# Reordering the start and the end of an attention loop: v's projection behind the first scores, normalisation behind the last maxima

## The diff under test

- The first half of v is projected behind the first two stacks and the second behind the fifth scores; ScalarE takes both out of PSUM in place of VectorE, without bv, which GpSimd adds to the core's x instead. The stacks are built in another order, the last of them behind the first shifted scores, and the third parts of k all come from VectorE.
- `rows_of_max` and `set_bias` come at the head of the third step of a unit (the fourth for units 1 and 15, whose rows come later), before that step's shifted scores. Weighing starts one step later.
- All eight o stay in `o_sb`. The first group's normalisation, its norms (with the root steps, which move from GpSimd to VectorE) and its rows follow the last maximum; VectorE takes the rows out of PSUM. The copy of an o comes one step later.
- The weights g of the experts go on the rows (`rT_high`, `rT_low`, one kind for shared and one for routed experts) and no longer on W1; GpSimd has four steps for an expert instead of five.
- Many waits of VectorE's small steps sit on the instruction (`held`) in place of ahead of it; these lines are left out of the diff.

```diff
@@ -54,17 +54,19 @@
 LEAD = 8
 ROWS_AT = 2
-WEIGH_AT = STEPS + 1
+WEIGH_AT = STEPS + 2
+COPY_AT = (WEIGH_AT + 2 * STEPS - 1) % STEPS
 PROBS_RING = 3
 VCOLS = P // HEADS
 LAST_STEP = STEPS * UNITS - 1
+FIRST_LATE = LAST_STEP - STEPS * 2 + 1
+WEIGHED_LATE = (50, 50, 50, 52, 54, 56, 57, 58, 60)
 TURNS = ((0, QUADS // GROUPS), (QUADS // GROUPS, QUADS - 1), (QUADS - 1, QUADS))
-TURN_STEPS = (STEPS * (PAIRS + 1) + 3, LAST_STEP - 2)
-O_AT = TURN_STEPS[0] + LEAD
-ROWS_STEP, SCORES_STEP = LAST_STEP + 2 - LEAD, LAST_STEP + 5 - LEAD
 SLOTS = 2
 EXP_BANKS = 3
@@ -85,11 +87,13 @@
-BUILD_ORDER = ((0, 0), (0, 1), (1, 0), (0, 2), (1, 1), (1, 2), (2, 0), (2, 1), (2, 2))
-BUILD_BANKS = (7, 3, 7, 4, 5, 7, 4, 5, 7)
+BUILD_ORDER = ((0, 0), (0, 1), (0, 2), (1, 0), (1, 1), (1, 2), (2, 0), (2, 1), (2, 2))
+BUILD_BANKS = (7, 3, 4, 7, 5, 4, 7, 5, 7)
 FIRST_KEYS = BUILD_ORDER.index((0, 1))
-BUILD_BEHIND = {1: 2, 2: 1, 3: 2, 4: 1, 5: 1}
+BUILD_BEHIND = {1: 2, 2: 1, 3: 2, 5: 1}
+V_BEHIND, V_AFTER = 4, 6
 FILLED = 6
...
-WARM_FIRST, WARM_TURNED, WARM_STACKS, WARM_STEP = 14, 2, 2, 2
+WARM_FIRST, WARM_TURNED, WARM_STEP = 14, 2, 2
@@ -144,24 +148,23 @@
     if s > LAST_STEP + 1:
         return TILES * QUADS
-    if s > STEPS * (UNITS - 1) + 1:
-        return TILES * (QUADS - 1) + 2 * (s - STEPS * (UNITS - 1) - 1)
-    behind = max(0, s - WEIGH_AT)
-    return min(behind + max(0, s - STEPS * (UNITS - 2) - 1), TILES * (QUADS - 1))
-def max_item(s):
-    return s if s <= O_AT else s + 1
+    if s >= FIRST_LATE:
+        return WEIGHED_LATE[s - FIRST_LATE]
+    return max(0, s - WEIGH_AT)
+def rows_at(u):
+    return ROWS_AT + (u in (1, UNITS - 1))
 def rows_item(u):
-    return 0 if u == 0 else CHUNKS * (u - 1) + 2 * ROWS_AT + 2 + u
+    return 0 if u == 0 else CHUNKS * (u - 1) + 2 * rows_at(u) + u
 def exp_item(m):
     u, j = divmod(m, CHUNKS)
-    return m + 1 + u + (1 if j > 2 * ROWS_AT + 1 and u + 1 < UNITS else 0)
+    return m + 1 + u + (1 if u + 1 < UNITS and j >= 2 * rows_at(u + 1) else 0)
 ROWS_BY_ITEM = {rows_item(u): u for u in range(UNITS)}
...
-        outs = sb("outs", [P, OWN, D], F32)
+        outs = y_all
...
-        turned_o = (max_slot[(O_AT + 1) % SLOTS], max_slot[1 - max_item(LAST_STEP) % SLOTS], misc)
-        rows_place, scores_place = ((max_slot[max_item(LAST_STEP) % SLOTS][:, i, :], misc) for i in range(2))
+        turned_o = (max_slot[1 - LAST_STEP % SLOTS], max_slot[1 - LAST_STEP % SLOTS], misc)
+        rows_place, scores_place = ((max_slot[LAST_STEP % SLOTS][:, i, :], misc) for i in range(2))
         gates_place = (exp_ring[(exp_item(CHUNKS * UNITS - 1) + 1) % EXP_BANKS], misc)
         build_bank = lambda j: bank[BUILD_BANKS[j]]
-        up_ps, y_ps = bank[0:4], bank[4:7]
+        v_bank = (bank[5], bank[6])
+        up_ps, y_ps = bank[2:4] + bank[0:2], bank[4:7]
...
-        FIRST_NORMS = 6
-        ROOT_STEPS = 4 * ROUNDS + 4
-        ROOTS_OF_UNIT = {12: range(0, 8), 13: range(8, ROOT_STEPS)}
-        NORM_STEPS = (0, FIRST_NORMS - 2)
+        NORM_STEPS = (0, NORM_PARTS - 4)
         ROUTE_STEPS = (0, GATE_STEPS[0])
-        W_STEPS = 5
+        W_STEPS = 4
         W_EARLY = 4
         CLEAR_AT = 11
-        W_OF_UNIT = {0: 2, 1: 3, 2: 3, 3: 3, **{u: 4 for u in (*range(4, 11), 14)}, 15: 7}
+        W_OF_UNIT = {0: 2, **{u: 3 for u in range(1, 13)}, 13: 2}
@@ -509,13 +509,16 @@
                         last = G.tensor_scalar(to, rows.to_broadcast([P, *to.shape[1:]]), 1.0, 1.0, ALU.mult, ALU.mult)
             last.then_inc(pick_ready, 1)
-            pool.wait_ge(part1_done, 3)
-            second = slice(HALF, T)
-            G.tensor_tensor(k_parts[:, 2, second], rest[:, 2, :], k_parts[:, 1, second], ALU.subtract).then_inc(second_ready, 1)
+            pool.wait_ge(parts_ready, 3)
             G.memset(ks[:, FILLED:, :].bitcast(F32), TWO_ONES).then_inc(ks_filled, 1)
             G.memset(mparts[:, :, :, :].bitcast(F32), 0.0).then_inc(mparts_zeroed, 1)
             G.memset(vst[:, :, :, DH:DH + 1], 1.0).then_inc(vst_padded, 1)
+            pool.wait_ge(xn_dve, 1)
+            pool.wait_ge(xn_act, 1)
+            pool.wait_ge(consts_in, 16)
+            own = x_res[:, 0:OWN, :]
+            G.tensor_tensor(own, own, matrix("bv").unsqueeze(1).to_broadcast([P, OWN, D]), ALU.add).then_inc(bv_added, 1)
             def clear_later():
...
-                weight = column("g", 0 if e < E_SHARED else 1)
                 raw, high, low = (w[:, e, :] for w in (w1_raw, w1_high, w1_low))
                 raw2, high2, low2 = (w[:, e, :, :] for w in (w2_raw, w2_high, w2_low))
                 if i == 0:
                     pool.wait_ge(w_in[e], 32)
                 after(pool, w_split, n)
                 if i == 0:
-                    last = G.tensor_scalar(high, raw, weight, 1.0, ALU.mult, ALU.mult)
+                    last = G.tensor_scalar(high, raw, 1.0, 1.0, ALU.mult, ALU.mult)
                 elif i == 1:
-                    last = G.tensor_scalar(raw, raw, weight, 1.0, ALU.mult, ALU.mult)
...
-            def root_step(i):
...
-                for i in ROOTS_OF_UNIT.get(u, ()):
-                    root_step(i)
@@ -666,8 +633,8 @@
             ln_apply(1)
             part0(1)
             part1(0)
+            A(loaded[:, 1:2], zeros[:, 0:1], ACT.Exp)
             part1(1)
-            A(loaded[:, 1:2], zeros[:, 0:1], ACT.Exp)
             part0(2)
             def keep_build(n):
@@ -680,10 +647,19 @@
                 else:
                     A(ks[:, p, (i - 1) * HALF:i * HALF], src, ACT.Identity, bias=column("fill")).then_inc(built, 1)
+            def take_v(i):
+                act.wait_ge(v_full, i + 1)
+                nc.scalar.copy(vst[:, 4 * i:4 * i + 4, :, 0:DH], v_bank[i][:, :].rearrange("p (t h d) -> p t h d", h=H, d=DH)
+                               ).then_inc(v_ready, 1)
             keep_build(0)
             part1(2)
-            for n in range(FIRST_KEYS + 1, BUILT * BUILDS):
+            take_v(0)
+            for n in range(FIRST_KEYS + 1, BUILT * BUILDS - 1):
                 keep_build(n)
+                if n == V_AFTER:
+                    take_v(1)
             def set_bias(u):
@@ -692,19 +668,17 @@
                      mrows_full, u + 1).then_inc(bias_set, 1)
             def copy_o(m):
-                j = m % (QUADS // GROUPS)
-                if j == 0:
-                    after(act, t_full, min(m, 1))
-                held(nc.scalar.copy(o_sb[:, j, :], o_ps[:, 0:QUERIES]), pv_done, TILES * (m + 1)).then_inc(o_copied, 1)
-            def take_rows(g):
-                act.wait_ge(rt_full, g + 1)
-                after(act, rT_split, g)
-                after(act, score_full, g)
-                nc.scalar.copy(rT[:, :], rows_place[g][:, 0:QUERIES]).then_inc(rT_ready, 1)
-                act.wait_ge(rT_ready, g + 1)
-                nc.scalar.copy(rT_high[:, g * QUERIES:(g + 1) * QUERIES], rT[:, :]).then_inc(high_ready, 1)
+                held(nc.scalar.copy(o_sb[:, m, :], o_ps[:, 0:QUERIES]), pv_done, TILES * (m + 1)).then_inc(o_copied, 1)
+            def take_rows():
+                act.wait_ge(rt_full, 2)
+                act.wait_ge(rT_split, 2)
+                act.wait_ge(score_full, 1)
+                nc.scalar.copy(rT[:, :], rows_place[1][:, 0:QUERIES]).then_inc(rT_ready, 1)
+                act.wait_ge(rT_ready, 2)
+                for i in range(2):
+                    A(rT_high[:, i, QUERIES:SHARE], rT[:, :], ACT.Identity, scale=column("g", i)).then_inc(high_ready, 1)
             def curve_scores(g):
                 act.wait_ge(route_step, ROUTE_STEPS[g] + 1)
@@ -718,21 +692,20 @@
             set_bias(0)
             for u in range(UNITS):
                 for d in range(STEPS):
+                    if u + 1 < UNITS and d == rows_at(u + 1):
+                        set_bias(u + 1)
                     for a in range(2):
                         m = CHUNKS * u + 2 * d + a
                         held(A(probs[:, u % PROBS_RING, 2 * d + a, :], exp_bank(m), ACT.Exp, scale=SCALE),
                              s2_full, m + 1).then_inc(exp_done, 1)
-                    if d == 0 and u % 2 == 1 and 1 < u < UNITS - 1:
+                    if (u, d) == (0, 0):
+                        keep_build(BUILT * BUILDS - 1)
+                    if u == UNITS - 1 and d == 0:
+                        copy_o(QUADS - 2)
+                    elif u % 2 == 1 and 1 < u < UNITS - 1 and d == COPY_AT:
                         copy_o(u // 2 - 1)
-                    elif d == ROWS_AT and u + 1 < UNITS:
-                        set_bias(u + 1)
-                    if (u, d) == (UNITS - 2, 3):
-                        copy_o(QUADS - 2)
-                    if STEPS * u + d == ROWS_STEP:
-                        take_rows(0)
-                    elif STEPS * u + d == SCORES_STEP:
-                        curve_scores(0)
+            curve_scores(0)
             for n, (e, lo, size) in enumerate(FFN):
                 for k in range(HCH + 1):
...
-            def take_v(i):
```

(170 more changed lines are left out.)

97 lines of the change are left out of this document (30 added, 67 removed).

## The computation

```python
mu, var = x.mean(-1), x.var(-1)                     # x: 4 x 1024 x 128, float32
x = x + attention(layernorm(layernorm(x)) ...)      # 16 heads of 8, softmax over all 1024 keys
    # inner layernorm without weights, then (xn * ln_g + ln_b) @ Wq + bq, and so for k and v
u = layernorm(x)                                    # no weights
h_s = sum over 2 shared experts of  gelu(rms(u) * g_shared @ W1 + b1) @ W2 + b2      # 128 -> 512 -> 128
scores = sigmoid(u @ centroids)                     # 8 routed experts, top 2
gk = top2(scores) / scores.sum(-1)
h_r = sum over the top 2 of  gk * (gelu(rms(u) * g_routed @ W1 + b1) @ W2 + b2)
out = x + u + h_s + h_r
```

## The kernel as it stood

| | |
|---|---|
| median of 2 runs | 183.18 us (183.13 to 183.22) |
| profiled execution | 184.78 us, span 183.0 us on core 7 |
| spans of all cores | 179.7 to 183.0 us |
| busy on core 7 | PE 168.1, DVE 151.3, ACT 142.2, POOL 88.1 us |
| granted clock of PE, cores 0, 1, 3 and 7 | 0.981 to 0.990 |
| the same, cores 2, 4, 5 and 6 | 0.998 to 1.000 |
| copies of v on DVE | 0.68 and 0.69 us |
| one maximum on DVE | 1.22 us, 4 in a row 4.61 us |
| first exponential, first up | 31.17 and 115.89 us |

### One profiled run, no edit

One profiled execution on the slowest core, in us unless ns is written; L12 is line 12 of the kernel. 1 busy time (PEld: TensorE's weight loads), 2 busy tenths in 40 slices (PEclk: granted clock), 3 DMA queues, 4 the chain that ended last, 5 costly groups with the idle time before them and its releaser, 6 DMA issues.

```text
span 183.0 us, 4299 instructions; the slowest of 8 cores (179.7 to 183.0 us)
## 1 busy us (share of the span) xinstructions
PE 168.1 (92%) x1475; PEld 97.4 (53%) x1475; DVE 151.3 (83%) x289; ACT 142.2 (78%) x308; POOL 88.1 (48%) x192
## 2 busy tenths in 40 slices
PE   5597778999999999999899989999999999999991
PEld 2245322333333333343233434689998988889980
DVE  6657599999999999999999816379996996598993
ACT  5528356899999999978899984899769799967860
POOL 7400414687788888884246886011054320055420
PEclk9969999999999999999999996999999999999999
DMA  4790371334990000000000000033000003300011
GB/s 114 200 312 31 90 215 41 100 106 112 311 328 26 0 4 0 4 0 5 0 0 5 0 4 2 0 128 107 0 4 2 0 0 114 122 0 0 0 34 30
DMA packets 8958, 11.67 MB, mean 64 GB/s; under 512 B 712, under 2 KB 5288, under 8 KB 8936
## 3 DMA queue, kind: packets, MB, share of 16 engines
q1 hardware_dynamic: 8936, 11.39, 20.6%
HBM read 9.63 MB, written 1.75 MB: 62 GB/s over the span
## 4 chain that ended last, share of the span: by engine, by line
PE 64%; DVE 16%; ACT 8%; issue 7%; DMA 2%; POOL 1%; POOLq 0%; DVEq 0%; ACTq 0%
PE bank L1249 16%; PE bank L1229 9%; PE slot L1201 5%; DVE halfmax L859 5%; ACT probs L724 5%; PE slot L1308 4%; PE bank L1365 4%; PE slot L1316 4%; PE slot L1315 4%; PE bank L1368 3%; PE bank L1367 3%; DMA x_res<-x 2%; DVE hid_low L1037 2%; PE bank L1261 2%; PE slot L1139 1%
## 5 line engine op out<-in xcount | busy, mean ns | idle before, releaser
L724 ACT ACTIVATE probs<-bank 128x512 f32<-128x512 f32 x128 | 69.5, 597 | 10.2 <-PE bank L1229 6.6
L859 DVE TENSOR_REDUCE halfmax<-slot 128x2 f32<-128x1024 f32 x64 | 75.1, 1218 | 2.2 <-PE slot L1201 1.9
L1037 DVE TENSOR_TENSOR hid_low<-hid,hid_high 128x256 fp32r<-128x256 f32 (+1 forms) x68 | 37.0, 568 | 10.2 <-ACT hid_high L748 9.5
L1249 PE MATMUL bank<-probs,vst 128*32 128x256 f32 x512 | 40.1, 395 | 1.1 <-ACT o_sb L698 1.0
L743 ACT ACTIVATE hid<-slot,given 128x256 f32<-128x256 f32 (+1 forms) x68 | 31.9, 512 | 6.1 <-PE slot L1316 6.1
L1229 PE MATMUL bank<-qs,ks 64*128 64x256 bf16 x256 | 27.6, 277 | 1.2 <-ACT qs L691 0.6
L1201 PE MATMUL slot<-ks,qs 64*128 64x512 bf16 x128 | 25.3, 378 | 2.8 <-DVE halfmax L859 1.7
L611 POOL TENSOR_TENSOR acc<-acc,gated 128x256 f32<-128x256 f32 (+1 forms) x11 | 11.1, 1006 | 28.3 <-DVE gated L1061 28.3
L748 ACT CAST hid_high<-hid 128x256 fp32r<-128x256 f32 (+1 forms) x55 | 23.3, 457 | 0.0
L1229 PEld LDWEIGHTS bank<-qs,ks 64*128 64x128 bf16 x256 | 8.7, 94 | 27.2 <-ACT probs L724 19.0
L1365 PE MATMUL bank<-hid_high,w_high 128*128 128x256 f32 (+1 forms) x68 | 21.2, 312 | 0.6 <-DVE hid_low L1037 0.6
(11 more groups left out here) (169 smaller groups left out, 244.1 us busy)
## 6 DMA issues: line engine op xcount, KB each, us to landing
w_raw<-w SPq DMA_DIRECT2D x20, 256.0 KB, 6.9
gate_in<-gates_scr SPq DMA_DIRECT2D x2, 640.0 KB, 5.0
ks<-k_scr SPq DMA_DIRECT2D x10, 96.0 KB
gate_in<-gates_scr SPq DMA_DIRECT2D x2, 384.0 KB, 5.2
x_res<-x SPq DMA_DIRECT2D x2, 256.0 KB, 4.1
k_scr<-k_parts SPq DMA_DIRECT2D x1, 480.0 KB, 3.5
qs<-q_scr SPq DMA_DIRECT2D x10, 48.0 KB
k_scr<-k_parts SPq DMA_DIRECT2D x1, 320.0 KB, 4.2
```

Source lines behind the costliest of these rows:

```text
L724: held(A(probs[:, u % PROBS_RING, 2 * d + a, :], exp_bank(m), ACT.Exp, scale=SCALE), s2_full, m + 1).then_inc(exp_done, 1)
L859: held(V.tensor_reduce(halfmax[:, u % 2, :, tile, half], max_slot[max_item(s) % SLOTS][:, :, :], AX.X, ALU.max), s1_full, 2 * (s + 1)).the ...
L1037: ins = V.tensor_tensor(hid_low[:, n % 2, k, 0:size], hid[:, n % 2, k, 0:size], hid_high[:, n % 2, k, 0:size].bitcast(F32), ALU.subtract)
L1249: last = mm(o_ps[VCOLS * h:VCOLS * (h + 1), 0:QUERIES], vst[:, c, head, :], probs[:, u % PROBS_RING, c // 2 * 2 + a, at], start=(c == 0), ...
```

## Measured

The kernel now needs 2.5% less time.

The kernel after takes 178.33 us (median of 11 runs), the kernel before beside it 183.3 us (10 runs): ratio 0.9747, 95% interval 0.9715 to 0.9778, 5.0 us or 2.5% faster. The forecast was 176.5 us, in a range of 173.3 to 180.0. The profiled execution took 178.27 us, with spans of 176.1 to 176.7 us. So the measured time is 1.6 us above the slowest core's span (1.8 us in the kernel before: 184.78 against 183.0).

The account below looks back on a forecast made before the run. The prediction took three engines at once to pace the attention loop. Last maximum near 97.6 us, 13.8 us to up(1) near 111.4, and 63.5 us of expert part gave 174.9; with 1.6 us for a clock dip 176.5 us, range 173.3 to 180.0.

Parts of the forecast that it names:

- The middle normalisation off VectorE: Attention loop, unit 12: taking the normalisation of half of o off VectorE there saves 2.5 us.
- Weighing a step later, rows and o copy moved: Attention loop: fewer waits for the o copy and the shifted rows, worth 1.8 us over 13 units.
- the pace of 4.83: Attention loop: a unit takes perhaps 4.83 us after the change, against 4.98 us between units 0 and 11 before.
- The new start: Head up to unit 0's end: v projections, spare matmuls and VectorE's two v copies leave the path, saving 2.2 us.
- 97.6 us for the last maximum: End of the attention loop: the last maximum ends near 97.6 us instead of 104.2.
- 13.8 us to the up matmuls: Tail: up(1) starts some 13.8 us after the maxima, near 111.4 us; before it took 15.3 us on core 7.
- the forecast 174.9 us: Whole kernel before the clock allowance: up(1) near 111.4 us, then an expert part of 63.5 us.
- core 7's 3.3 us of lower clock: Old tail: 3.3 of core 7's 15.3 us were its lower clock, so the tail loses 1.8 us against an undisturbed core.
- the first up 9 us behind the last maximum: Tail: normalisation, root steps, turning, scaling and splitting of rows run in series, some 9 us to the first up.
- the expert part as unchanged: Expert part: it keeps its 63.5 us after up(1).
- The serial root steps: Tail, rival: root steps and gates idle TensorE 5 us or more, clock falls, loop stays at 4.97; about 184 us.
- The clock term: Around 105 to 115 us: 1.6 us added for a clock dip on the slowest core, as half the cores had one.

## Review

### Why the prediction was right, and which of its steps were off

The main cause of the measured 5.0 us (183.3 to 178.3) is that the attention loop ends its maxima 4.9 us sooner (97.63 us instead of 102.51, on a core at full clock). Behind them 1.6 us is lost up to the first matmul back from the hidden layer (first down), 0.3 us is won back in the expert part, and 0.2 us is lost behind the last store, so that such a core's span falls by 3.4 us (3.6 by the medians of the fastest cores, 179.7 to 176.1). The slowest core gains another 1.2 us, as its clock no longer drops, and 0.2 us is in the distance from its span to the time. The part at the maxima splits in three, each measured by a kernel of its own. These kernels completed unit 0 at the same time as cores 3 and 4 of the new kernel (23.54 us, core 2 at 23.71), so they are compared with the last maximum of those, 97.46 us. A unit is four steps of the loop.

- **The middle normalisation off VectorE: 2.1 us.** Before, unit 12 took 7.46 us against 4.89 after, because VectorE normalised half of o between maxima. With VectorE work of about that size, and nothing else, put back into the new kernel the unit took 7.06 us, the last maximum came at 99.55 us instead of 97.46 and the time rose from 178.33 to 180.45 us. The prediction had 2.5 us for this step; the right mechanism, 0.4 us too large, since the units behind the pause run faster for a while (4.72 us each for units 13 and 14 of before, against 4.89).
- **Weighing a step later, rows and o copy moved: 1.6 us.** With the old places put back in the new kernel the last maximum came at 99.06 us and the time was 179.8 us. Every second unit, the one with an o copy, then took 5.17 us and the others 4.89; in the new kernel every unit from unit 4 on takes 4.89. TensorE's waits for the o copies were 1.5 us in all with the old places and 0.3 us with the new. Predicted were 1.8 us, from 4.98 to 4.83 us a unit over 13 units, which would make 1.95. The step that was off is the pace of 4.83: it counted on a gain from the shifted rows too, but a unit without an o copy took 4.89 us before as well (units 6, 8 and 10), with TensorE busy for 4.89 of 4.90 us.
- **The new start: 1.35 us.** With the new start alone in the old kernel it completed unit 0 at 23.55 us instead of 25.60, but the last maximum only at 101.16 instead of 102.51, and the time fell from 183.35 to 182.58 us. The prediction had 2.2 us, and took all of it as kept. The rest was spent in the loop: the first units after it ran up to 0.3 us slower than before (5.64 us against 5.35 for unit 1).

These make 5.04 of the 5.05 us from 102.51 to 97.46. The prediction's 97.6 us for the last maximum agrees with the measured 97.46 to 97.63, but by luck, as two errors cancel: it started from the times of core 7, whose unit 0 at 27.3 us already held 1.7 us of lower clock (a core at full clock had 25.6), and it then took 6.5 us off for the three parts, 1.45 us too much.

**Behind the last maximum** the prediction had 13.8 us to the up matmuls of the second expert entry, up(1), and 63.5 us from there. Measured were 14.4 and 64.3 us, 1.4 us more together, which is the distance between the forecast 174.9 us for a core at full clock and the measured 176.3. These steps were off:

- It charged all of core 7's 3.3 us of lower clock to the tail, and so had 12.0 us for the old kernel from the last maximum to up(1), when a core at full clock took 13.8. The tail became 0.6 us longer, not 1.8.
- It put the first up 9 us behind the last maximum, and it came 10.6 us behind (10.1 before). TensorE was busy for 4.00 of the 4 us from 104 to 108 ahead of it, on core 2.
- It took the expert part as unchanged. ScalarE, in order, now waits 1.45 us for the turned gates in front of gelus that are due, as the gates come only at 111.5 us; the first down started 2.69 us behind up(1) instead of 1.68. With that copy put behind the third gelu it was 1.65 us, and the last VectorE instruction came 0.9 us sooner (172.09 against 173.02, both on core 7).

The serial root steps, feared as a way to a slower kernel that leaves TensorE idle for 5 us and more, did no harm: the normed rows were done at 104.7 us and then waited 1.9 us for TensorE's turn, and on core 2 TensorE was busy for at least 1.69 of each 2 us between 100 and 116.

**The clock term.** The prediction added 1.6 us for a core whose clock drops near the end. Before, 60 of 144 core executions (one core in one execution) had a mean clock of 0.991 or less, and the slowest core of an execution stood 1.8 us above the fastest (medians 181.5 and 179.7 us). After, it was 3 of 88, and the distance 0.6 us (176.7 and 176.1): 1.2 us of the gain. The kernel before with six matmuls on zeros put in TensorE's waits had 3 of 80, and a distance of 0.75 us. What the rows show: on core 0 of the old kernel TensorE was busy 1.44 of the 2 us from 106 to 108, its granted clock fell to 0.83 and then to 0.50 (1.2 GHz) in the next two stretches; on core 0 of the new kernel it was busy for at least 1.72 of each 2 us between 100 and 116, at 1.00. TensorE: Matmul & The Clock Gate, Part 1, of the Trainium skill states that the throttled state is the default and activity releases it; the runs agree, as those six matmuls on zeros in the old kernel brought the low clocks down. They cost each core 0.6 us, and the time stayed within its uncertainty (182.89 against 183.35 us, interval of the ratio 0.9950 to 1.0009). So the clock follows the waits; it isn't certain in any one execution, for core 2 had the same waits (1.43 of 2 us busy) and kept 1.00.

**The sum.** 174.9 + 1.6 gave 176.5. The measured time is 176.3 us at full clock, 0.4 us to the slowest core, and 1.6 us between that core's span and the time. That last term was in front of me (184.78 us beside a span of 183.0) and was left out; the clock term, which didn't come, stood in for it. So the 176.5 us came within 1.8 us of the time partly by luck.

### What to carry to other kernels

Take the terms of a sum from a core at full clock, and put the clock and the distance from span to time in as terms of their own; the slowest core's page mixes them into every stage. Where three engines run a loop at nearly one pace, a burst on one of them can cost nearly all of its length at the end (2.1 of 2.2 us here, with 8 steps of lead), while a gain at the head can be partly taken up by the pace of the others (0.7 of 2.05 us here). Look at single units before taking an average pace: here every second one held the wait. When work is moved behind the last step, look for in-order engines that wait for its result in front of other work that is due.

### What the runs showed of the hardware

- Waits that add up to a mere 0.56 of 2 us on TensorE, and 0.21 of the next 2, were followed by a fall of its granted clock to 0.50 on some cores of an execution and not on others with the same waits. The prediction took these drops over as given.
- The start of the last instruction is a poor mark of the end. In before the store of the last rows was issued 0.10 us behind the end of VectorE's last operation (177.59 us, core 2), in after 0.47 us (174.04). But that operation itself followed the one ahead of it 0.53 us later in before and 0.17 us in after, so from the end of the last but one to the store it was 1.05 and 1.07 us. With the new start alone in the old kernel it was 1.43 us, and both waits were long. Why is open; no run was made for it.
- The change of ScalarE's table took 1.28 us (108.99 to 110.27) and the gelu followed at 110.28. ScalarE: Activation LUTs, What ACT_TABLE_LOAD costs, of the Trainium skill measures about 1283 ns for the load; the trace agrees. The page adds about 1380 ns of drain to a switch; this trace doesn't show it, as from the end of the instruction ahead of the load (108.96) to the gelu it was 1.32 us in all.
